# A new instruction order on all engines of a gated attention and mixture-of-experts block, with a hand-ordered start

## The edit

Three things change. The order of the operations within a step is new on all engines, and so are the PSUM banks: VectorE's `finish` moves to stage 5, part of the experts from stage 3 to stage 4, the output projection from stage 2 to 3, `values` from stage 0 to 1, and ScalarE's step has three fetches of each table where it had four. `STAGES` goes from 6 to 8 (SyncE's order now spans eight stages). Stage 0 of the first pair is taken out of `step` and written out on each engine, in four PSUM banks of its own, with `x_in` as the first load. The late weights, the experts among them, are loaded after the first pair's queries are stacked, the expert biases come as 16 rows and one transpose where they were eight strided loads, and the subtraction of the last expert column (`shift_experts`) moves from VectorE to GpSimd, behind its step 1.

```diff
-        STAGES = 6
+        STAGES = 8
-        O_PROJ = 3
+        O_PROJ = 4
-        MIX_T = 4
+        MIX_T = 3
-        S_BANK = [1, 0, 2, 1, 1, 0, 1, 0]
-        T_BANK = [0, 1, 0, 1, 1, 0, 1, 2]
-        E_BANK = [5, 2, 6, 5, 2, 6, 5, 6]
+        S_BANK = [1, 2, 0, 1, 0, 2, 0, 1]
+        T_BANK = [2, 0, 0, 1, 0, 1, 0, 1]
+        E_BANK = [5, 6, 2, 6, 5, 2, 6, 5]
-        ROW_BANK = [3, 3]
+        ROW_BANK = [3, 4]
+        C_T0, X_T0, KEYS0, QUERIES0 = 3, 4, 5, 6
+        SHIFT_STEP = 2
 # SyncE
+            sp.dma_start(x_in[:], x_pairs[0]).then_inc(x_loaded, 16)
             sp.dma_start(cst[:], consts).then_inc(ld_consts, 16)
...
-            for e in range(NE):
-                sp.dma_start(w_nat[:, 6 + e], L0_ffn_expert_w[e]...).then_inc(ld_experts, 16)
-            load_weights(WO)
-            load_weights(WC)
...
-            for e in range(NE):
-                sp.dma_start(eb_col[:, e, :], L0_ffn_expert_b[e].rearrange("(a p) -> p a", p=P),
-                             allow_slow_non_contiguous=True).then_inc(ld_rest, 16)
+            def load_late():
+                sp.wait_ge(w_cleared, 1)
+                sp.dma_start(w_nat[0:NE, 5, 0, :], L0_ffn_gate_w).then_inc(ld_gate, 16)
+                load_weights(WO)
+                load_weights(WC)
+                sp.dma_start(eb_rows[:], L0_ffn_expert_b.rearrange("e (a p) -> (e a) p", p=P)).then_inc(ld_rest, 16)
+                for e in range(NE):
+                    sp.dma_start(w_nat[:, 6 + e], L0_ffn_expert_w[e]...).then_inc(ld_experts, 16)
...
                 stack(QS[b], q_part, (0, 0, 0, 1, 1, 2), q_stacked)
+                if p == 0:
+                    load_late()
 # TensorE: the start, and prepare_late
+            prepare_first(0)
+            transpose_context(0)
+            prepare_first(1)
+            transpose_xn(0)
+            keys(0)
+            prepare_first(2)
+            queries(0)
+            pe.wait_ge(k32_ready, 1)
+            pe.wait_ge(q32_ready, 1)
             step(0, 0)
...
                 for n in range(N_LATE):
+                    if n == len(LATE):
+                        pe.wait_ge(ew_biased, 1)
 # ScalarE: one step after the change
+                if on[4]: silu(p[4], 3); fetch_exp(1)
+                if on[3]: attention_hi(p[3])
+                if on[2]: exps(p[2], 3); exps(p[2], 4)
+                if on[4]: fetch_silu(2); silu(p[4], 4); silu(p[4], 5)
+                if on[0] and p[0] > 0: context_hi(p[0])
+                if on[4]: silu(p[4], 6)
+                if on[3]: norm_2(p[3])
+                if on[0] and p[0] > 0: norm_1(p[0])
+                if on[4]: silu(p[4], 7); fetch_exp(3)
+                if on[0] and p[0] > 0: keys_out(p[0])
+                if on[3]: xn2_hi(p[3])
+                if on[2]: exps(p[2], 5)
+                if on[1]: rows_out(p[1], 0)
+                if on[3]: logits_out(p[3])
+                if on[0] and p[0] > 0: xn_hi(p[0])
+                if on[3]: router_exp(p[3])
+                if on[2]: exps(p[2], 6); exps(p[2], 7)
+                if on[3]: fetch_silu(4); silu(p[3], 0); silu(p[3], 1); fetch_exp(5)
+                if on[0] and p[0] > 0: queries_out(p[0])
+                if on[1]: exps(p[1], 0)
+                if on[4]: mixture_hi(p[4])
+                if on[1]: values_out(p[1]); exps(p[1], 1); rows_out(p[1], 1); exps(p[1], 2)
+                if on[3]: fetch_silu(6); silu(p[3], 2)
 # GpSimd: the start
+            deviation_1(0)
+            first_keys(0)
+            rest_keys(0)
+            first_queries(0)
+            rest_queries(0)
+            for i in range(SHIFT_STEP):
+                step(i, i)
+            shift_gate()
+            shift_experts()
+            run_steps(pool, step, SHIFT_STEP)
```

More of the change, by code:

```diff
@@ L314, in flamingo_block, with first @@
         N_LATE = len(LATE) + NE
-        N_SECOND = 16 * 6
+        N_SECOND = 16 * 2
+        def first(p, bank, bank_of_first):
+            return banks[bank_of_first if p == 0 else bank]
         block = ctx.enter_context(nc.Block())
@@ L405, in step @@
                 half = halves(r)
[L406 to L410, removed]
-                if on[2]:
-                    stack_maxima(p[2], 1, half[2])
-                if on[1]:
[L414 to L419, removed]
+                if on[4]:
+                    load_residual(p[4])
+                if on[2]:
+                    load_x(p[2])
+                if on[4]:
+                    stack_maxima(p[4], 0, half[4])
+                if on[3]:
+                    stack_keys(p[3], half[3])
+                if on[4]:
+                    stack_maxima(p[4], 1, half[4])
+                if on[3]:
+                    stack_queries(p[3], half[3])
+                if on[7]:
+                    store(p[7])
+                if on[1]:
+                    load_context(p[1])
             step(0, 0)
@@ L521, in _, with prepare_first @@
             pe.wait_ge(ld_consts, 16)
-            for n, m in enumerate(EARLY):
+            def prepare_first(n):
+                m = EARLY[n]
                 pe.wait_ge(ld_w[m], 32 if m < 2 else 16)
@@ L539, in transpose_context @@
                 pe.wait_ge(c_loaded, 16 * p + 16)
-                transpose4(banks[C_T], c_in, ct_done)
+                transpose4(first(p, C_T, C_T0), c_in, ct_done)
             def keys(p):
@@ L545, in keys @@
                 pe.wait_ge(cTl_ready, p + 1)
-                project_T(banks[KEYS], WK, cT_hi, cT_lo, k_done)
+                project_T(first(p, KEYS, KEYS0), WK, cT_hi, cT_lo, k_done)
             def values(p):
@@ L555, in transpose_xn @@
                 pe.wait_ge(xn_ready, p + 1)
-                transpose4(banks[X_T], xn, xt_done)
+                transpose4(first(p, X_T, X_T0), xn, xt_done)
             def queries(p):
@@ L561, in queries @@
                 pe.wait_ge(xTl_ready, p + 1)
-                project_T(banks[QUERIES], WQ, xT_hi, xT_lo, q_done)
+                project_T(first(p, QUERIES, QUERIES0), WQ, xT_hi, xT_lo, q_done)
             def transpose_xn2(p):
@@ L626, in step @@
[L626 to L629, removed]
+                if on[0] and p[0] > 0:
+                    turn((mTl_ready, p[4] - 1, 1, 1), (q32_ready, p[0] - 1, 1, 1), (xTl_ready, p[0] - 1, 1, 1),
+                         (row_ready, p[1] - 1, 2, 1), (k32_ready, p[0] - 1, 1, 1), (cTl_ready, p[0] - 1, 1, 1))
@@ L639, in step @@
-                    scores_T(p[2], 7, half[2])
+                    turn((max_ready, p[1] - 1, 8, 8), (exp_ready, p[2] - 1, 8, 8), (exp_ready, p[2] - 1, 8, 6),
+                         (max_ready, p[1] - 1, 8, 4), (max_ready, p[1] - 1, 8, 1), (exp_ready, p[2] - 1, 8, 4))
+                    scores_T(p[2], 3, half[2])
+                    turn((exp_ready, p[1] - 1, 8, 3), (exp_ready, p[1] - 1, 8, 2), (max_ready, p[1] - 1, 8, 7),
+                         (exp_ready, p[2] - 1, 8, 7), (max_ready, p[1] - 1, 8, 5), (max_ready, p[1] - 1, 8, 3),
+                         (exp_ready, p[2] - 1, 8, 5))
@@ new lines, in step @@
+                    scores_T(p[2], 4, half[2])
+                if on[3]:
+                    turn((y_ready, p[4] - 1, 1, 1), (row_ready, p[1] - 1, 2, 2), (v_ready, p[1] - 1, 2, 2),
+                         (x1_ready, p[3] - 1, 1, 1))
+                    output_projection(p[3])
+                if on[4]:
+                    turn((acc_step, p[3] - 1, 16, 8), (exp_ready, p[1] - 1, 8, 1), (max_ready, p[1] - 1, 8, 6),
+                         (rsub_ready, p[3] - 1, 1, 1), (x2l_ready, p[3] - 1, 1, 1), (max_ready, p[1] - 1, 8, 2),
+                         (acc_step, p[4] - 1, 16, 12))
+                    expert_unit(p[4], 5)
@@ L640, in step @@
+                if on[1]:
+                    turn((x1_ready, p[3], 1, 1), (y_ready, p[4] - 1, 1, 1), (row_ready, p[1] - 1, 2, 2),
+                         (v_ready, p[1] - 1, 2, 2))
+                    values(p[1])
                 if on[4]:
@@ L666, in step @@
                     scores(p[1], 3, half[1])
+                if on[3]:
+                    turn((max_ready, p[1], 8, 2), (acc_step, p[4], 16, 12), (acc_step, p[3] - 1, 16, 8),
+                         (exp_ready, p[1] - 1, 8, 1), (max_ready, p[1] - 1, 8, 6), (rsub_ready, p[3] - 1, 1, 1),
+                         (x2l_ready, p[3] - 1, 1, 1))
+                    transpose_xn2(p[3])
+                if on[2]:
+                    turn((o_ready, p[2] - 1, 2, 2), (o_ready, p[2] - 1, 2, 1))
+                    times_v(p[2], 0)
@@ new lines, in step @@
+                if on[1]:
+                    turn((max_ready, p[1], 8, 3), (exp_ready, p[2], 8, 5), (exp_ready, p[1] - 1, 8, 3),
+                         (exp_ready, p[1] - 1, 8, 2), (max_ready, p[1] - 1, 8, 7), (exp_ready, p[2] - 1, 8, 7),
+                         (max_ready, p[1] - 1, 8, 5))
+                    scores(p[1], 4, half[1])
+                if on[2]:
+                    turn((max_ready, p[1], 8, 4), (max_ready, p[1], 8, 1), (exp_ready, p[2], 8, 4),
```

(248 more changed lines are left out.)

261 lines of the change are left out of this document (78 added, 183 removed).

## What the kernel has to compute

```python
# x, ctx: (64, 128, 256)
q = (layernorm(x) @ wq.T + bq) * 16 ** -0.5
k = ctx @ wk.T + bk ;  v = ctx @ wv.T + bv
o = softmax(causal(q @ k.T)) @ v                 # for each of 16 heads
x = x + tanh(g_xattn) * (o @ wo.T + bo)
t = layernorm(x)
p = softmax(t @ gate_w.T)                        # 8 experts, the best two are kept
mixed = sum(w_top2 * silu(t @ expert_w[e].T + expert_b[e]))
x = x + tanh(g_ffn) * (mixed @ combine_w.T)
```

## The kernel as it stood

| what | value |
|---|---|
| median of 3 runs | 1068.67 us |
| the profiled execution | 1066.81 us |
| its span in the trace | 1065.1 us |
| TensorE busy | 994.8 us (93%) |
| VectorE busy | 854.8 us (80%) |
| ScalarE busy | 887.9 us (83%) |
| GpSimd busy | 577.7 us (54%) |
| chain that ended last | TensorE 48%, ScalarE 34%, issue 9%, VectorE 5%, DMA 2% |

### Its profile

How to read it: one execution, slowest core, us unless ns; L and a number is a source line. 1 busy time by engine, 2 the same in 40 slices (tenths; PEclk the granted TensorE clock), 3 DMA queues, 4 the chain that set the end, 5 groups by cost and what they waited for, 6 DMA issues and landing times.

```text
span 1065.1 us, 31485 instructions
## 1 busy us (share of the span) xinstructions
PE 994.8 (93%) x10558; PEld 822.7 (77%) x10558; DVE 854.8 (80%) x3539; ACT 887.9 (83%) x1647; POOL 577.7 (54%) x1029
## 2 busy tenths in 40 slices
PE   4486999999999999999999999999999999999976
PEld 3365888888888888888888888888888888888755
DVE  6565888888888888888888888888888888888864
ACT  2153988888899888888998888889988888898876
POOL 2355655665565556655655566556655665655310
PEclk9598999999999999999999999999999999999998
DMA  6556555453455654544565545345555444454000
GB/s 166 79 87 90 91 101 98 78 85 70 81 96 102 101 94 83 77 75 81 98 101 101 95 81 77 73 81 100 101 101 95 80 76 76 80 101 81 22 11 20
DMA packets 101552, 90.18 MB, mean 85 GB/s; under 512 B 15880, under 2 KB 101392, under 8 KB 101392
## 3 DMA queue, kind: packets, MB, share of 16 engines
q1 hardware_dynamic: 101392, 88.18, 47.5%
HBM read 28.89 MB, written 8.39 MB: 35 GB/s over the span
## 4 chain that ended last, share of the span: by engine, by line
PE 48%; ACT 34%; issue 9%; DVE 5%; DMA 2%; SPq 2%; POOL 1%; ACTq 0%; DVEq 0%; POOLq 0%
PE bank L510 20%; PE bank L452 9%; ACT L907 7%; ACT L904 6%; ACT eT_own L799 6%; PE bank L443 5%; ACT xn L792 4%; ACT bank L824 4%; PE bank L434 4%; PE bank L482 2%; PE bank L466 2%; PE bank L498 2%; PE bank L572 2%; DVE x2T_lo L989 2%; ACT k L869 2%
## 5 line engine op out<-in xcount | busy, mean ns | idle before, releaser
L1087 DVE CUSTOM_DVE_ANT_0 unused<-bank,cst 128x128 f32<-128x128 f32 x1024 | 228.2, 286 | 25.9 <-PE bank L466 25.0
L510 PE MATMUL bank<-ew_hi,x2T_hi 128*128 128x512 f32 x512 | 211.1, 412 | 3.5 <-DVE mix L1115 3.5
L510 PE MATMUL bank<-ew_lo,x2T_hi 128*128 128x512 f32 x512 | 202.6, 396 | 0.0
L510 PE MATMUL bank<-ew_hi,x2T_lo 128*128 128x512 f32 x512 | 202.6, 396 | 0.0
L1115 DVE SCALAR_TENSOR_TENSOR mix<-bank,w_tok,mix 128x256 f32<-128x256 f32 x448 | 186.5, 475 | 19.3 <-ACT bank L824 19.3
L907 ACT ACT_TABLE_LOAD x128 | 164.2, 1283 | 2.2
L904 ACT ACT_TABLE_LOAD x128 | 164.2, 1283 | 2.2
L824 ACT ACTIVATE bank<-bank 128x512 f32<-128x512 f32 x256 | 148.7, 582 | 1.7 <-PE bank L510 0.9
L1096 DVE RECIPROCAL inv_sum<-bank 128x256 f32<-128x256 f32 x64 | 111.1, 1736 | 8.2 <-PE bank L498 8.1
L510 PEld LDWEIGHTS bank<-ew_hi,x2T_lo 128*128 128x128 f32 x512 | 96.4, 188 | 23.2
L510 PEld LDWEIGHTS bank<-ew_hi,x2T_hi 128*128 128x128 f32 x512 | 96.7, 189 | 20.2 <-DVE mix L1115 5.1
(11 more groups left out here) (143 smaller groups left out, 2439.9 us busy)
## 6 DMA issues: line engine op xcount, KB each, us to landing
KS<-k_part SPq DMA_DIRECT2D x192, 128.0 KB, 4.5
QS<-q_part SPq DMA_DIRECT2D x192, 128.0 KB, 4.6
c_in<-in_ctx_dram SPq DMA_DIRECT2D x32, 256.0 KB, 5.4
x_in<-in_x_dram SPq DMA_DIRECT2D x32, 256.0 KB, 5.6
x_res<-in_x_dram SPq DMA_DIRECT2D x32, 256.0 KB, 5.3
out_dram<-y SPq DMA_DIRECT2D x32, 256.0 KB, 2.3
w_nat<-in_L_ffn_expert_w_dram SPq DMA_DIRECT2D x8, 256.0 KB, 5.3
QS<-max_row SPq DMA_DIRECT2D x128, 4.0 KB, 1.8
```

Of the source, the lines that this page charges most:

```text
L510: last = mm(bank[:, :], l, r, start=n == 0, stop=n == len(terms) - 1)
L1087: last = v.tensor_tensor_reduce(unused[:, u % 2, g, :], bank[:, g * P:(g + 1) * P], causal, -1.0, 3.4e38, ALU.add, ALU.min, accum_out=neg_ ...
```

## Timing with the edit

Slower: a run takes 4.7% more time than it did.

The changed kernel takes 1119.32 us (median of 4 runs, 1118.54 to 1119.46) where the kernel before takes 1068.88 us in the same comparison: a ratio of 1.0473, 95% interval 1.0456 to 1.049. It is 50 us slower.

A forecast was written before the change was run, and what follows sets the result against it. The prediction took TensorE to set the time in the filled pipeline. It summed gains of 3 (middle), 4 (start), 3 (row maxima) and 2 (end) to 12 us, so 1057 us, range 1043 to 1069 us.

The forecast's parts named there:

- The term of -3 us: Filled pipeline: a better order wins 3 us of TensorE's idle 0.8%, about 7 us of some 830.
- The strongest way to the other side: New bank order makes TensorE wait 0.5 us more in each of 32 steps: 16 us, about 1073 us; chance slower 0.14.
- the first scores: Start: with keys and queries in own banks and no expert loads ahead of stacking, first scores about 10 us earlier.
- The amount given back: Start: part of the 10 us lost to later experts and 16 subtractions (7.66 us on VectorE) moved to GpSimd.
- The term of -4 us: Start: 4 us kept of first scores coming about 10 us earlier, after part is given back.
- the -3 us for SyncE's order: Wait of 6.34 us for the row maxima at 92.20, laid to SyncE's old order: half counted, 3 us.
- The end: Last steps: two steps each save a pair of table loads that partly lie on the chain, for 2 us.

The follow-up runs named there:

- the two swaps: Changed kernel with attention_hi ahead of unit 3's SiLU and table load, and xn2_hi ahead of keys_out and the first normalisation, on ScalarE: 1057.71 us, ratio 0.991.
- the first swap: Changed kernel with attention_hi made before the SiLU of expert unit 3 and its table load on ScalarE: 1085.24 us (one run).

## Afterwards

### Why the prediction was wrong

The main cause of the measured outcome: in the new order ScalarE makes two of TensorE's inputs too late, once per pair each, and TensorE, which was busy 198.36 of 200 us before, has no slack to absorb it. The period of a pair (the time from one pair's output to the next) rose from 30.5 to 31.9 us, which is 41 of the 52 us of span that were lost. With these two handovers moved forward in ScalarE's order, and nothing else changed, the kernel took 1057.7 us, 61.6 us less than the changed kernel and 0.9% less than the one before. A second, separate cause is worth 11 us: the subtractions on the expert weights went to GpSimd, and with them back on VectorE alone the kernel took 1108.3 us.

Point by point:

- The prediction said that ScalarE loses two table loads per pair, but is not the limit, and that a better order wins 3 us of TensorE's idle time. This is the step that failed. The loads went as said (ScalarE's busy time fell from 887.9 to 810.7 us), but a smaller busy share says nothing about when each result leaves the engine. The attention output was complete at 508.28 us, and ScalarE took it up at 511.45 us, behind the rest of one table load, two SiLUs and a second table load; TensorE waited 0.85 us for it in every pair, and 0.66 us for the router's input, which stood behind a normalisation, a SiLU, a table load and the keys. The term of -3 us measured +41 us. For the filled pipeline the prediction looked for waits in the banks alone and priced none for an input that comes late.
- The strongest way to the other side was put as a wait of 0.5 us per pair from the new bank order, for 1073 us, with a chance of 0.14. A wait per pair is what came, but there were two, three times as long together, and their cause was not a bank: with the same new banks and only ScalarE's order mended neither is left. A bank wait came as well, but a small one: `MIX_T` moved to bank 3, which the queries use, and the transpose of the mixture now waits until ScalarE has read them, some 0.25 us per pair by the rows in the last section; with ScalarE's order mended it is gone too. Both handovers could be read from the two orders. `attention_hi` now stood behind `silu(p[4], 3)` and `fetch_exp(1)`, while `output_projection` had moved from the end of TensorE's step to near its beginning; and `norm_1`, which had stood ahead of `norm_2`, now stood between it and `xn2_hi`.
- That the new order has something to win in the filled pipeline was right, and its size was put too low. With the two handovers mended the period is 29.8 us, 0.7 us below that of the kernel before, and the way from the first to the last output is 17 us shorter (897.5 against 914.5 us). The prediction bounded the gain by TensorE's idle 0.8%; yet TensorE's busy time also fell, from 994.8 us before to 984.7 us. The idle share sets no such bound, since a part of each pause is booked as busy time (see the last section). Which change of order won the 0.7 us was not isolated.
- At the start the first scores were expected 10 us sooner and came 8 us sooner (33.06 against 41.06 us). The amount given back was mis-sized. The prediction priced the subtractions by VectorE's 7.66 us; GpSimd took 14.59 us, and TensorE stood 12.07 us for them. The term of -4 us, together with the -3 us for SyncE's order, measured +11.6 us at the first output (158.8 against 147.2 us before). With the subtractions on VectorE the first output came at 145.5 us, with the two swaps alone at 154.0 us, and with both at 142.4 us: so the late handovers cost a few us of this start too, and without both faults the new start is 4.8 us ahead of the old one.
- The wait for the row maxima in the second step was to be halved from 6.34 us, for 3 us. It was 2.49 us in the changed kernel, 3.85 us less; whether SyncE's order did it was not tested.
- The end was to give 2 us through fewer table loads. It gave nothing that can be seen: from the fourth-last output to the last it is 64.6 us before (997.1 to 1061.7), 65.1 us in the changed kernel (1049.2 to 1114.3) and 65.0 us with the two handovers mended (986.5 to 1051.5).

The duration of a table load in the trace, 1283 ns, agrees with the Trainium skill, "ScalarE: Activation LUTs", section "What ACT_TABLE_LOAD costs". That section adds a drain of about 1.4 us to each switch, which this trace does not show: the load that starts at 510.05 us, 0.02 us behind the end of a SiLU, is followed by an activation at 511.34.

### What to carry to other kernels

When the limiting engine works in order and has hardly any idle time (here 0.8%), read a reordering by its handovers, not by busy shares: for each thing that it waits for, count what stands ahead of the producing operation in its producer's queue, table loads included, and compare with the work that stands ahead of the consumer. Waits of under 1 us that recur in every step are worth at least their full size times the number of steps: here 1.51 us per pair in the trace, some 48 us in 32 pairs, and 62 us measured. After a large slowdown look for them first, since the rest of the new order may be good: here two moves on one engine turned a kernel 4.7% slower than the one before into one 0.9% faster, and with the subtractions back on VectorE it was 2.3% faster.

### What the runs showed of the hardware

GpSimd took 0.91 us (14.59 / 16) for the subtraction of a column from 128x255 float32 elements, and VectorE 0.48 us (7.66 / 16) for the same instruction; for 8x255 elements GpSimd took 0.93 us, so that the number of partitions made no difference there.

```profile
51.50 0.93 POOL L1297 TENSOR_SCALAR w_nat<-w_nat 8x255 f32<-8x255 f32 x1
```

The Trainium skill, "GPSIMD Engine Reference", section "4.1 Engine selection", calls operations with one input on GpSimd roughly line-rate; by these rows it is 1.9 times slower than VectorE here, and the page's opening rule, that VectorE is roughly twice as fast for ordinary elementwise work, holds.

Taking a wait away gave more than the trace had put down to it. Over long stretches the periods are 31.91 us in the changed kernel (158.8 to 956.6 us, 25 pairs), 30.78 us with the attention output moved forward (280.6 to 957.7 us, 22 pairs) and 29.77 us with the router's input moved as well (274.4 to 959.2 us, 23 pairs). That is 1.13 us for a wait of 0.85 us, and 1.00 us for two waits of 0.63 and 0.18 us (with the first handover mended, the trace books 8.2 and 2.3 us for them in 13 pairs). TensorE's busy time fell with them, from 996.7 us over 990.5 us to 984.7 us, for the same number of matmuls.

The starts of the matmuls show where the rest was. First the changed kernel, at the output projection (L466), the router (L588) and the transpose of the mixture (L448), each with the matmuls ahead of it; then the same places with both handovers mended:

```profile
511.47 0.61 PE L496 MATMUL bank<-QS,KS 98*128 98x128 bf16 x8
512.93 0.48 PE L466 MATMUL bank<-w_hi,oT_hi 128*128 128x256 f32 x2 [0.85 <-DVE oT_lo L1152]
...
524.73 0.22 PE L486 MATMUL bank<-ident_b,max_part 128*32 128x128 bf16 x1
525.61 0.41 PE L588 MATMUL bank<-x2T_hi,gw 128*32 128x256 f32 x2 [0.66 <-DVE x2T_lo L1034]
...
534.33 0.39 PE L480 MATMUL bank<-KS,QS 96*128 96x128 bf16 x4
534.86 0.66 PE L448 MATMUL bank<-cst,mix 128*128 128x128 f32 x4
```

```profile
505.30 0.39 PE L480 MATMUL bank<-KS,QS 96*128 96x128 bf16 x4
505.58 0.66 PE L448 MATMUL bank<-cst,mix 128*128 128x128 f32 x4
...
514.08 0.61 PE L496 MATMUL bank<-QS,KS 98*128 98x128 bf16 x8
514.50 0.48 PE L466 MATMUL bank<-w_hi,oT_hi 128*128 128x256 f32 x2
...
526.22 0.22 PE L486 MATMUL bank<-ident_b,max_part 128*32 128x128 bf16 x1
526.34 0.41 PE L588 MATMUL bank<-x2T_hi,gw 128*32 128x256 f32 x2
```

Without a wait, the next matmul starts before the record of the one ahead has ended: 0.42 us behind the start of eight matmuls whose record is 0.61 us long. So a wait first uses up this overlap, which is booked as busy, and only then shows as idle time. From start to start the first wait costs 1.46 - 0.42 = 1.04 us where the trace books 0.85, the second 0.88 - 0.12 = 0.76 us where it books 0.66, and the third 0.53 - 0.28 = 0.25 us where it books next to nothing. That makes up nearly all of the 1.13 and the 1.00 us, and the overlap of 0.19 us in each of 32 pairs comes to the 6 us by which the busy time fell with the first swap.
